# A layer of recurrent gates and a sign-weight FFN: the last 512 columns as two tiles of 256, the last products regrouped, one row addition on another engine

**Trace summary.** One profiled execution on the slowest core, in us unless ns is written; L12 is line 12 of the kernel. 1 busy time (PEld: TensorE's weight loads), 2 busy tenths in 40 slices (PEclk: granted clock), 3 DMA queues, 4 the chain that ended last, 5 costly groups with the idle time before them and its releaser, 6 DMA issues.

```text
span 628.6 us, 7036 instructions; the slowest of 8 cores (620.9 to 628.6 us)
## 1 busy us (share of the span) xinstructions
PE 564.7 (90%) x2560; PEld 251.4 (40%) x2560; DVE 326.7 (52%) x284; ACT 281.7 (45%) x236; POOL 142.2 (23%) x189
## 2 busy tenths in 40 slices
PE   1779999999999999999999999819999999997950
PEld 0324444444444444444444444304444444443420
DVE  0314410002677777766777763254665665666861
ACT  3052012334777676777767634112333343342332
POOL 1106020000400010000000002213445444555542
PEclk9979999999999999999999999959999999999975
DMA  8999982002492223222321039870546654434421
GB/s 172 155 294 176 167 128 48 1 1 34 58 153 42 33 35 48 35 34 37 49 33 18 3 86 263 317 202 18 133 62 132 160 149 118 101 85 134 133 84 68
DMA packets 42450, 62.89 MB, mean 100 GB/s; under 512 B 19632, under 2 KB 19632, under 8 KB 42288
## 3 DMA queue, kind: packets, MB, share of 16 engines
q1 hardware_dynamic: 31904, 43.52, 26.0%
q0 software_dynamic: 10368, 18.88, 20.7%
q10 hardware_dynamic: 144, 0.04, 0.1%
HBM read 68.72 MB, written 8.39 MB: 123 GB/s over the span
## 4 chain that ended last, share of the span: by engine, by line
PE 77%; DMA 9%; DVE 5%; POOL 3%; issue 2%; ACT 2%; SPq 1%; DVEq 0%; POOLq 0%; ACTq 0%
PE psB L206 22%; PE psA L206 22%; PE psA L247 13%; PE psB L305 6%; PE psB L288 5%; DMA A<-x 4%; PE psA L197 3%; PE psB L197 3%; DMA A<-xn 2%; PE psB L247 2%; DVE A L416 2%; DMA A<-Wffn 1%; POOL A L786 1%; DMA A<-Wxf 1%; DVE A L436 1%
## 5 line engine op out<-in xcount | busy, mean ns | idle before, releaser
L206 PE MATMUL psB<-A 128*128 128x512 bf16 x640 | 141.4, 379 | 0.0
L206 PE MATMUL psA<-A 128*128 128x512 bf16 x640 | 141.4, 379 | 0.0
L247 PE MATMUL psA<-A 128*128 128x512 bf16 x448 | 100.8, 379 | 0.0
L206 PEld LDWEIGHTS psB<-A 128*128 128x128 bf16 x640 | 62.7, 98 | 75.5
L206 PEld LDWEIGHTS psA<-A 128*128 128x128 bf16 x640 | 62.6, 98 | 75.6
L305 PE MATMUL psB<-A 128*128 128x512 bf16 x240 | 58.7, 401 | 20.7 <-DVE A L391 15.3
L551 ACT ACTIVATE A<-A,dvec_sb 128x512 bf16<-128x512 f32 x32 | 22.9, 721 | 98.0 <-DVE A L401 97.9
L247 PEld LDWEIGHTS psA<-A 128*128 128x128 bf16 x448 | 43.8, 98 | 52.9
L373 DVE TENSOR_TENSOR A<-A 128x2048 f32<-128x2048 f32 x16 | 36.7, 2293 | 52.1 <-ACT A L541 52.1
L368 DVE TENSOR_SCALAR A<-A,dvec_sb 128x2048 f32<-128x2048 f32 x16 | 20.6, 1286 | 73.0 <-ACT A L536 72.7
L288 PE MATMUL psB<-A 128*128 128x512 bf16 x240 | 54.2, 379 | 0.9 <-DVE A L408 0.8
(11 more groups left out here) (63 smaller groups left out, 506.0 us busy)
## 6 DMA issues: line engine op xcount, KB each, us to landing
A<-x SPq DMA_DIRECT2D x16, 512.0 KB, 10.5
A<-x SPq DMA_DIRECT2D x32, 256.0 KB, 4.3
A<-xn SPq DMA_DIRECT2D x16, 512.0 KB, 5.2
out<-A SPq DMA_DIRECT2D x16, 512.0 KB, 5.2
A<-Wffn SPq DMA_DIRECT2D x8, 512.0 KB, 11.9
A<-Wxf POOLq DMA_DIRECT2D x8, 256.0 KB, 8.7
A<-Wxb POOLq DMA_DIRECT2D x8, 256.0 KB, 12.0
A<-Wgxf POOLq DMA_DIRECT2D x8, 256.0 KB, 4.0
```

What stands on the lines that cost most here:

```text
L206: last = e.matmul(ps[:, t * 512:(t + 1) * 512], wt[:, k * 128:(k + 1) * 128], mv[:, k * 2048 + t * 512: k * 2048 + (t + 1) * 512], start=k ...
L247: mm = e.matmul(ps, a4[:, c:c + 128], hv[:, k * 2048 + t * 512: k * 2048 + (t + 1) * 512], start=d == 0 and k == 0, stop=d == 1 and k == C ...
```

**Starting point.**

| what | before |
|---|---|
| time, median of 3 runs | 629.65 us (629.33 to 629.68) |
| the profiled execution's own time | 630.59 us |
| its span (slowest core; all: 620.9 to 628.6) | 628.6 us |
| TensorE matmul busy | 564.7 us, 90% |
| VectorE busy | 326.7 us, 52% |
| ScalarE busy | 281.7 us, 45% |
| GpSimd busy | 142.2 us, 23% |
| granted TensorE clock, mean of the core | 0.961 |

**Computes.**

```python
xg = gelu(x)                                   # x: 2048 rows of 1024, one of these per core
x_fwd = rglru(xg, ...)                         # products with 1024x1024 weights, gates, a scan
x_bwd = rglru(xg, ..., reverse=True)           # each ends in h @ Wo + bo
y = (x_fwd + x_bwd) / 2 + x                    # phase 5
z = gelu(y) @ ld_W + ld_b + x                  # phase 6, "ld"
x1 = layernorm(x + z)
w = where(weights >= 0, 1, -1)
f = clip((x1 @ w.T) * scale + bias, -100, 100) # phase 7, "sign"
out = layernorm(x1 + f)
```

**Modification.** The last 512 columns of phases 5 to 7 become two groups of 256, so phase 5 has 40 units, the last 16 of them 256 columns wide. The main loop of 8 turns stays as it is written, but its last four turns now hold the narrow units; two more turns with four narrow units each, one phase 6 and one phase 7 tile, follow. Two phase 6 tiles and three phase 7 tiles are left behind the loops, and both phase 6 tiles stand ahead of the three of phase 7. The tiles 14 and 15 use other PSUM banks than before, and the x1 of tile 15 an SBUF place of its own. The addition of the FFN bias row moves from GpSimd to VectorE, directly ahead of the clip. The places of the narrow slices in the gelu and in the loads of x are left out of the diff below.

```diff
@@ -105,7 +105,16 @@
     def g2(t):
         return a3[:, 8192 + (t % 2) * 4096: 8192 + (t % 2 + 1) * 4096]
 
+
+    def cols(t):
+        return (512 * t, 512) if t < 3 else (1536 + 256 * (t - 3), 256)
+
+    def tile_of(j):
+        return (j // 4, j % 4) if j < 12 else (3 + (j - 12) // 2, j % 2)
+
     def x1v(j):
+        if j == NJ - 1:
+            return bfv(0, 1024)
         return bfv(73728 + 2048 * (j % 3), 1024)
 
     def x1tv(j):
@@ -117,10 +126,10 @@
         return stat_sb[:, c:c + 1]
 
     def b6(j):
-        return 0 if j == 14 else 4
+        return 0 if j == 15 else 4
 
     def b7(i):
-        return 0 if i == 14 else 6
+        return 2 if i == 14 else 4 if i == 15 else 6
 
     sem = nc.alloc_semaphore
     d_vec = sem("d_vec")
@@ -242,10 +251,11 @@
         def half5(u, d, ks, ps, t):
             o = u % CH
             hv = a1 if d == 0 else a2
+            c0, w = cols(t)
             for k in ks:
                 c = 8192 * d + o * 1024 + k * 128
-                mm = e.matmul(ps, a4[:, c:c + 128],
-                              hv[:, k * 2048 + t * 512: k * 2048 + (t + 1) * 512],
+                mm = e.matmul(ps[:, 0:w], a4[:, c:c + 128],
+                              hv[:, k * 2048 + c0: k * 2048 + c0 + w],
                               start=d == 0 and k == 0, stop=d == 1 and k == CH - 1)
             return mm
 
@@ -275,17 +285,18 @@
 
         def u6(j):
 
-            t, jj = divmod(j, 4)
+            t, jj = tile_of(j)
+            w = cols(t)[1]
             if j == 0:
                 e.wait_ge(s_y, 6)
                 e.wait_ge(d_wld, 128)
-            else:
-                e.wait_ge(s_r1, min(j, 14))
+            elif j < 15:
+                e.wait_ge(s_r1, j)
             if jj == 0:
                 e.wait_ge(s_g2, 8 * (t + 1))
             for k in range(CH):
                 for c in range(2):
-                    mm = e.matmul(bank(b6(j) + c), g2(t)[:, k * 512 + jj * 128: k * 512 + (jj + 1) * 128],
+                    mm = e.matmul(bank(b6(j) + c), g2(t)[:, k * w + jj * 128: k * w + (jj + 1) * 128],
                                   wld[:, k * 1024 + c * 512: k * 1024 + (c + 1) * 512],
                                   start=k == 0, stop=k == CH - 1)
             mm.then_inc(s_p6, 1)
@@ -295,10 +306,10 @@
             if i == 0:
                 e.wait_ge(s_y, 8)
                 e.wait_ge(s_sgn, 8)
-            elif i == 14:
+            elif i < 14:
+                e.wait_ge(s_sc, i)
+            elif i == 15:
                 e.wait_ge(s_r1, 15)
-            else:
-                e.wait_ge(s_sc, min(i, 14))
             e.wait_ge(d_xt[i % 4], 16 * (i // 4 + 1))
             for k in range(CH):
                 for c in range(2):
@@ -330,11 +341,15 @@
             u5(17 + 2 * i)
             u7(3 + i)
 
-        u6(12)
-        u7(11)
-        u6(13)
+        for i in range(2):
+            u5(32 + 4 * i)
+            u5(33 + 4 * i)
+            u6(12 + i)
+            u5(34 + 4 * i)
+            u5(35 + 4 * i)
+            u7(11 + i)
+
         u6(14)
-        u7(12)
         u6(15)
         u7(13)
         u7(14)
@@ -398,7 +413,8 @@
             if u >= 2:
                 e.wait_ge(s_g2, u - 1)
             ps = bank(u) if u < 8 else bank((u - 8) % 3)
-            e.scalar_tensor_tensor(u_ap[u % 2], ps, 0.5, xd_ap(u),
+            w = cols(u // CH)[1]
+            e.scalar_tensor_tensor(u_ap[u % 2][:, 0:w], ps[:, 0:w], 0.5, xd_ap(u)[:, 0:w],
                                    ALU.mult, ALU.add).then_inc(s_y, 1)
 
         def r1(j):
@@ -426,17 +442,26 @@
             e.scalar_tensor_tensor(f_ap[i % 4], banks2(b7(i)), 2.0, fsc,
                                    ALU.mult, ALU.mult).then_inc(s_sc, 1)
 
-        def r2(i):
-
+        def biased(i):
+
+            e.wait_ge(s_sc, i + 1)
+            e.tensor_add(f_ap[i % 4], f_ap[i % 4], fbi).then_inc(s_fb, 1)
             e.wait_ge(s_fb, i + 1)
             e.tensor_scalar(f_ap[i % 4], f_ap[i % 4], 100.0, -100.0,
                             ALU.min, ALU.max).then_inc(s_cl, 1)
+
+        def summed(i):
+
             e.wait_ge(s_cl, i + 1)
             e.wait_ge(s_x1, i + 1)
             e.scalar_tensor_tensor(f_ap[i % 4], f_ap[i % 4], 1.0, x1v(i),
                                    ALU.mult, ALU.add, accum_out=st("sum2", i)).then_inc(s_r2, 1)
             e.wait_ge(s_r2, i + 1)
             e.tensor_scalar_mul(st("nm2", i), st("sum2", i), -1.0 / D).then_inc(s_n2, 1)
+
+        def r2(i):
+            biased(i)
+            summed(i)
 
 
         for u in range(5):
@@ -484,20 +509,23 @@
             x1(4 + i)
             scaled(3 + i)
 
-        r2(10)
-        r1(12)
-        scaled(11)
-        x1(12)
-        r1(13)
-        r2(11)
-        x1(13)
+        for i in range(2):
+            y(32 + 4 * i)
+            r2(10 + i)
+            y(33 + 4 * i)
+            r1(12 + i)
+            y(34 + 4 * i)
+            y(35 + 4 * i)
+            x1(12 + i)
+            scaled(11 + i)
+
         r1(14)
-        scaled(12)
+        biased(12)
+        r1(15)
         x1(14)
-        r2(12)
-        r1(15)
+        summed(12)
+        x1(15)
         scaled(13)
-        x1(15)
         r2(13)
         scaled(14)
         r2(14)
...
@@ -596,15 +625,18 @@
             gelu(17 + 2 * i)
             norm2(2 + i)
 
-        sq2(10)
-        sq1(12)
-        norm2(10)
-        sq1(13)
-        sq2(11)
+        for i in range(2):
+            gelu(32 + 4 * i)
+            sq2(10 + i)
+            gelu(33 + 4 * i)
+            sq1(12 + i)
+            gelu(34 + 4 * i)
+            gelu(35 + 4 * i)
+            norm2(10 + i)
+
         sq1(14)
-        norm2(11)
+        sq1(15)
         sq2(12)
-        sq1(15)
         norm2(12)
         sq2(13)
         norm2(13)
...
@@ -695,19 +728,22 @@
         xd(19)
         xt(3)
         for i in range(8):
-            if i < 6:
-                xd(20 + 2 * i)
-                xd(21 + 2 * i)
+            xd(20 + 2 * i)
+            xd(21 + 2 * i)
             xt(4 + i)
             xa(7 + i)
             store(1 + i)
+        xd(36)
+        xd(37)
+        xd(38)
+        xt(12)
         xa(15)
-        xt(12)
         store(9)
+        xd(39)
         xt(13)
         store(10)
+        store(11)
         xt(14)
-        store(11)
         xt(15)
         for i in range(12, NJ):
             store(i)
@@ -781,48 +817,33 @@
             e.wait_ge(s_rs2, i + 1)
             e.tensor_tensor(st("nmr2", i), st("nm2", i), st("rs2", i), ALU.mult).then_inc(s_nmr, 1)
 
-        def bias_row(i):
-            e.wait_ge(s_sc, i + 1)
-            e.tensor_tensor(f_ap[i % 4], f_ap[i % 4], fbi, ALU.add).then_inc(s_fb, 1)
-
         for j in range(4):
             xa_row(j)
 
         rstd1(0)
         rstd1(1)
-        bias_row(0)
         rstd2(0)
         rstd1(2)
         xa_row(4)
-        bias_row(1)
         rstd2(1)
         rstd1(3)
         xa_row(5)
-        bias_row(2)
 
         for i in range(8):
             rstd2(2 + i)
             rstd1(4 + i)
             xa_row(6 + i)
-            bias_row(3 + i)
 
         rstd2(10)
         rstd1(12)
         xa_row(14)
-        bias_row(11)
+        rstd2(11)
         rstd1(13)
         xa_row(15)
-        rstd2(11)
         rstd1(14)
-        bias_row(12)
-        rstd2(12)
         rstd1(15)
-        bias_row(13)
-        rstd2(13)
-        bias_row(14)
-        rstd2(14)
-        bias_row(15)
-        rstd2(15)
+        for i in range(12, NJ):
+            rstd2(i)
 
     with nc.Block() as block:
         @block.tensor
```

More of the change, by code:

```diff
@@ L550, in gelu @@
             e.wait_ge(s_y, u + 1)
-            e.activation(g2(t)[:, o * 512:(o + 1) * 512], u_ap[u % 2],
+            w = cols(t)[1]
+            e.activation(g2(t)[:, o * w:(o + 1) * w], u_ap[u % 2][:, 0:w],
                          AF.Gelu_apprx_tanh, bias=dvec_sb[:, 16 + o:17 + o]).then_inc(s_g2, 1)
@@ L555, in sq1 @@
             e.wait_ge(s_n1, j + 1)
-            if j >= 3:
+            if 3 <= j < 15:
                 e.wait_ge(s_q2, j - 2)
@@ L631, in xd @@
             t, o = divmod(u, CH)
+            c0, w = cols(t)
             if u >= 12:
                 e.wait_ge(s_y, u - 3)
-            e.dma_start(xd_ap(u), x_hbm.ap()[o * 128:(o + 1) * 128, t * 512:(t + 1) * 512]
+            e.dma_start(xd_ap(u)[:, 0:w], x_hbm.ap()[o * 128:(o + 1) * 128, c0:c0 + w]
                         ).then_inc(d_xd[u if u < 8 else u % 4], 16)
```

**Outcome.** The kernel now needs 1.4% less time.

The changed kernel takes 620.64 us (median of 4 runs, 620.09 to 621.33) against 629.5 us before (629.33 to 629.68). The ratio is 0.9855, with a 95% interval of 0.9839 to 0.9871: 1.45% or about 9 us faster.

A forecast was written before the change was run, and what follows sets the result against it. TensorE bounds the loop; the loops end 13.8 us later, at 579.7, and 36 us behind them give 616. About 4 us lost in narrow turns make the span 620, time 620.8; predicted 620.5, 8 in 10 between 615 and 627.

The forecast's parts named there:

- The move of four sets: Tail into loops: four sets move, TensorE's total work stays; without a stall the loops end 13.8 us later, at 579.7.
- The end behind the loops: Behind the loops, VectorE's passes in order: last normalisation ends about 31.5 us later, then 4.6 to the end, 36 us.
- The price of the narrow turns: Four narrow loop turns: VectorE needs about 12.3 us against TensorE's 10.4; of some 8 us, about 4 remain.
- The bias row: On VectorE, in the narrow turns and the last second layernorms: the addition costs about 1.14 us a pass.
- The order of the last sets: Behind the loops: VectorE's passes were summed in the new order, with no separate size given for the order.
- The way to slower: VectorE holds every narrow turn at 13.8 us; loops end at 593.5, 36 us follow, about 630.6; slower had chance 0.07.

**Why the prediction came true, and which of its steps did not.**

The forecast was 620.5 us, and 620.64 were measured. The main cause of the 9 us is the joint work of three parts: four sets of products moved from the end of the kernel, where they waited for a chain of layernorms, into the loops; the bias row's addition on VectorE instead of GpSimd, which keeps VectorE's turn short enough for that; and both last phase 6 tiles ahead of three phase 7 tiles. With all three, and a plain copy in place of the turning transfer, the kernel was 9.8 us faster than before; with the split and the order but the bias row on GpSimd 0.5 us slower, within the noise; with the bias row on VectorE alone 2.8 us faster; with all but the split 2.7, and with all but the new order 4.1. So without the bias row's move the other two gain nothing, and with it neither of them gives more than 1.3 us without the other. The parts don't add up.

That the time was met within 0.2 us is partly luck. The span was forecast 2.2 us too long (620 against 617.8 us), and the time 0.8 us above the span, where the profiled execution took 620.09 us, 2.3 above its span.

**The move of four sets: right.** The forecast said that the loop is bound by TensorE without a gap, that the nine sets behind it fill only half of their 62.7 us, and that four of them would lengthen the loops by 4 x 3.45 = 13.8 us. From the second phase 7 tile to the loop's last one it went from 124.3 to 140.4 us, 16.0 more: the 13.8, 1.6 of waiting in the narrow turns, and 0.6 besides, part of it because a set of 256 columns takes 1.75 us, not half of 3.45.

**The end behind the loops: right within 1 us.** Forecast were 31.5 us from the loops' end to the end of the last normalisation and 4.6 to the end of the kernel; measured were 32.2 and 4.9. VectorE's passes stand in a row there, as the sum had them: three readouts at 592.87, 597.90 and 602.94, each with its second layernorm behind it. The forecast missed the turned tiles 14 and 15, for which TensorE waits 2.32 and 1.01 us, at no cost, since VectorE is busy.

**The price of the narrow turns: right in kind, too high.** Of the loop turns, four hold units of 256 columns. VectorE was to need 12.3 us for such a narrow turn, where TensorE's work is 10.4, and TensorE was to lose 4 us in the four; VectorE needed 11.87 and TensorE lost 1.6. The span was overestimated by about 2 us: 1.8 in these turns and the narrow sets, 1.2 by an earlier start of the loop on that core, and the longer end gives 1.1 back.

**The bias row: the step that failed.** The forecast counted it as a cost alone, 1.14 us in each of VectorE's turns. The pass does cost 1.22 us. But on GpSimd the same addition stands between VectorE's readout and its clip, 2.35 us and a hop each way, and VectorE works in order. In the full turns, 13.8 us of TensorE's work each, VectorE waits there for TensorE anyway, as one turn of the kernel before shows (L786 is the addition on GpSimd, L401 VectorE's readout of phase 5, L432 the clip):

```profile
539.76 2.34 POOL L786 TENSOR_TENSOR A<-A 128x1024 f32<-128x1024 f32 x1 [2.02 <-DVE A L426]
...
541.91 0.69 DVE L401 SCALAR_TENSOR_TENSOR A<-psA,A 128x512 f32<-128x512 f32 x1 [2.30 <-PE psA L247]
542.52 0.68 DVE L432 TENSOR_SCALAR A<-A 128x1024 f32<-128x1024 f32 x1
```

VectorE's 2.30 us of waiting are for TensorE; when the clip's turn comes, the addition is done, and nothing is lost: with the bias row on VectorE alone, this stretch of full turns took the same 124.3 us. In the narrow ones, where TensorE needs 10.4 us, VectorE's turn sets the pace, and the longer way counts. With the bias row put back on GpSimd, VectorE's narrow turn was 12.91 us instead of 11.87, with 2.27 us of waiting ahead of the clip; the four turns took 4.2 us more, and the end 5.8 more: the whole gain. At the end the last additions stood 7.48 us apart instead of 5.04, because the clip waited 3.87 us there: 2.34 for the addition, some 1.3 in which GpSimd did the small operations of the tile before, and the hops. How much of that a better place in GpSimd's order would have saved is not shown. A forecast for the split with the row left on GpSimd, made in the same manner, would have been wrong; I made one, 2 to 3 us more than the changed kernel, and it was 10.3.

**The order of the last sets: not priced.** The forecast took the new order as given, and put nothing on it. With the old order back, tile 15's phase 6 waits behind a phase 7 tile that waits for its own turned x1, and with the copy in place of the turn the kernel took 5.7 us more than the changed one.

**The way to slower: not taken.** VectorE was to hold each narrow turn at the old 13.8 us, for about 630.6 us. Even with the bias row on GpSimd the turn was 12.91 us; the time was then that of the kernel before all the same, because the end was 5.8 us longer too.

**What to carry to other kernels.**

When work moves from a drained end into a loop, reckon the loop's new turn against every other engine's turn, with its waits and not only its passes: here 13.8 us of TensorE had hidden an engine hop that a turn of 10.4 could not. A pass of 1.2 us on a busy engine can be cheaper than one of 2.4 on an idle engine, if the busy one waits for it in order. And undo each part of such a change by itself: the bias row alone was worth 2.8 us, the split and the order without it nothing, and all three 9.8.

**What the runs showed of the hardware.**

**A VectorE pass and a GpSimd pass hold each other up.** The timeline of the changed kernel (start, us, engine, line, operation, idle before) has both directions: L432 is VectorE's x1 pass, L448 its addition of the bias row, L802 a row addition on GpSimd, and L806, L809 and L818 are GpSimd's operations of the second layernorm on one element per partition.

```profile
519.34 2.35 POOL L802 TENSOR_TENSOR A<-A 128x1024 f32<-128x1024 f32 x1
...
519.55 2.69 DVE L432 TENSOR_SCALAR A<-A,stat_sb 128x1024 bf16<-128x1024 f32 x1 [2.10 <-POOL stat_sb L809]
...
592.14 0.81 DVE L432 TENSOR_SCALAR A<-A,stat_sb 128x1024 bf16<-128x1024 f32 x1 [0.65 <-POOL stat_sb L809]
...
599.23 1.23 DVE L448 TENSOR_TENSOR A<-A 128x1024 f32<-128x1024 f32 x1
599.38 1.13 POOL L806 TENSOR_SCALAR stat_sb<-stat_sb 128x1 f32<-128x1 f32 x1 [5.17 <-ACT A L592]
...
600.65 1.01 POOL L809 TENSOR_TENSOR stat_sb<-stat_sb,mhalf_sb 128x1 f32<-128x1 f32 x1
...
601.80 0.90 POOL L818 TENSOR_TENSOR stat_sb<-stat_sb 128x1 f32<-128x1 f32 x1
```

The x1 pass takes 2.69 us where it starts just behind GpSimd's L802 and 0.81 us where GpSimd is quiet (592.14); the first was in the forecast, at 2.4 us. The other direction was not: GpSimd's small operations, 0.19, 0.55 and 0.19 us long elsewhere, take 1.13, 1.01 and 0.90 us while VectorE works on the last tiles. L806 starts 0.15 us behind VectorE's L448 and ends 0.05 us behind it. Together these three take 3.04 us instead of 0.93. Moving the bias row to VectorE brought this about: with the row back on GpSimd, VectorE waits at that point, and the three take 0.19, 0.55 and 0.19 us (602.98 to 604.19 there). The last tile's, behind all VectorE work, are short again. The price is about 1.0 us by my estimate: ScalarE normalises tile 14 only when its small operations are done, and the squares of tile 15, for which VectorE is ready at 607.95, stand behind that in ScalarE's order:

```profile
607.83 1.24 ACT L597 ACTIVATE A<-A,stat_sb 128x1024 f32<-128x1024 f32 x1 [2.67 <-POOL stat_sb L818]
608.98 1.13 ACT L592 ACTIVATE A<-A,stat_sb 128x1024 bf16<-128x1024 f32 x1
```

The Trainium skill, page "SBUF — State Buffer", section "Who interferes with whom", states that a VectorE instruction with two SBUF inputs contends with a GpSimd instruction that reads SBUF; L448 and L806 agree. The same section of the Trainium skill states that in VectorE's 2-port modes, which tensor_scalar can enter, whoever issues first gets the shared ports for the whole instruction and the other blocks. L432 behind L802 agrees, though no row here shows in which mode L432 ran.

**A gap of TensorE costs more than its length, not always.** With the bias row on GpSimd, the set of 16 products behind 2.44 us of idle time took 5.30 us where 3.61 is usual; without the split, the one behind 4.48 us took 6.19, and one behind 2.16 us 5.30. In the changed kernel the set behind 2.32 us took its usual 3.61. So the length of the gap alone doesn't tell. The granted clock does: behind the 2.44 us it was 0.53 from 549.40 to 552.00 us, nearly all of it the lower of the two levels (1.2 GHz, not 2.4), behind the 2.16 us 0.54 from 595.90 to 599.00, and behind the 2.32 us of the changed kernel 1.00 from 593.30 to 597.00.

**The same pass on the two engines.** The addition of a 128 x 1024 f32 row tile takes 1.22 us on VectorE and 2.35 on GpSimd, 1.9 times. The Trainium skill, page "GPSIMD Engine Reference", section "3.1 Elementwise — side-by-side cycle accounting", gives 1.96 for the same addition twice as wide; the trace agrees.
